# A Perceiver block on one core: where VectorE makes the lo halves of the exponentials in the second cross attention's loop

## The chip, the cores and the metric

The kernel runs on one core of one Trainium2 chip, as one program. The metric is the device time of one execution in microseconds (us), taken as the median of several runs. Five engines take part: TensorE (PE in the rows; its weight loads are PEld), VectorE (DVE), ScalarE (ACT), GpSimd (POOL) and SyncE (SP), each with its own queue of instructions that it works through in the order written. They wait for each other on semaphores.

## What is computed

Two layers of a Perceiver run one after the other, each with a cross attention from 8 batches of 64 latent tokens (256 wide) to 8 contexts of 1601 rows (192 wide), a self attention and a mixture of experts. The change lies in the second layer's cross attention:

```python
xn = layer_norm(x, g_x, b_x)                 # (8, 64, 256)
cn = layer_norm(context, g_c, b_c)           # (8, 1601, 192)
q = (xn @ Wq)  # 16 heads of 64
k = (cn @ Wk)
v = (cn @ Wv)
attn = softmax(q @ k^T / 8)                  # per batch and head: 64 x 1601
return (attn @ v) @ Wo
```

## The kernel before, in words

`stage_l1_cross` folds the key weights into the queries, so that a query of 192 values (64 queries x 16 heads = 1024 columns, two halves of 512) meets the normed context itself. Everything is kept as a float16 hi part and a float16 lo part (the rest), and products are made of both.

The stage's main block (`main` true, name "loop") has 8 turns, one for each batch b. A turn has 13 steps n, one for each tile of 128 context rows (the last has 65). In a turn two things are interleaved: the attention of batch b, and the preparation of batch b + 1 (statistics, norm, hi and lo halves, transposes, and the maximum score of each query over all rows, which becomes the shift under the exponential).

For the attention of b, step n:

- PE `score(n, c)`, c = 0 and 1: five matmuls of 512 columns each into one half of the PSUM tensor `psS` (L2853).
- ACT `exp(n, c)`: two activations of that half, one to `e32` in float32 (a view of `y`, L2909) and one to `eh` in float16 (L2910).
- DVE `lo_half(n, c)`: el = e32 - eh (L2961). It waits for `exp(n, c)`.
- PE `weigh(n - 1, c)`: twelve matmuls (L2867, L2869, L2871), which need eh and el of the step before.

For batch b + 1:

- DVE `stage0` (L2643, L2645), `stage1` (L2650) and `stage2` (L2946, L2947): moments, norm, lo parts of tiles; ACT makes the hi part between the last two (L2931).
- PE job `t` (L2817 to L2819) transposes a tile two steps later, and ACT takes it from PSUM (L2915, L2916).
- PE jobs `m{tile}.{c}` (L2831), one step later again: eight matmuls that fill the one bank of `psM` with the scores of 512 queries. DVE `take(job)` (L2954) reduces the bank to maxima in `tops` and frees it. There is one bank, so PE starts an `m` job only when DVE has done the take of the job before it.

Not every step has the same jobs, as 13 tiles are spread over 10 steps: steps 0, 1 and 2 have no `m` jobs, steps 3, 6 and 9 have four, and steps 4, 5, 7, 8, 10, 11 and 12 have two. PE's order within a step is: m job 0, score 0, transpose, m job 1, score 1, (transpose or m job 2), weigh 0, (m job 3), weigh 1. I call the m jobs of a step M0 to M3, their takes K0 to K3, the scores S0 and S1, the weighings W0 and W1, the lo halves L0 and L1. At a turn's end DVE reduces `tops` to the shift and PE spreads it (L2841).

Of the kernel before, what the change touches and what calls it, by code (L numbers as in the profile page):

```python
# [2587 lines left out]
def stage_l1_cross(core, ready, coming, after):  # L2588
# [20 lines left out]
    def tiles(k):  # L2609

        return [m for m in range(KT) if m * 10 // KT == k]
# [8 lines left out]
    with ExitStack() as ctx:  # L2620
# [19 lines left out]
        def stage0(dve, m, j):  # L2640

            dve.wait_ge(raw_loaded[m >= SPLIT], j * 16 + 16)
            dve.bn_stats(stats[:, m, :], raw[:, m, :]).then_inc(statted.sem, 1)  # L2643
            wait_apart(dve, statted.sem, statted.at(j, m), core.spare)
            dve.bn_aggr(aggr[:, m, :], stats[:, m, :]).then_inc(aggred.sem, 1)  # L2645

        def stage1(dve, m, j):

            dve.wait_ge(rooted.sem, rooted.at(j, m))
            dve.tensor_scalar(raw[:, m, :], raw[:, m, :], aggr[:, m, 0:1], rstd[:, m:m + 1],  # L2650
                              ALU.subtract, ALU.mult).then_inc(zeroed.sem, 1)
# [10 lines left out]
        with ExitStack() as inner:  # L2662
# [5 lines left out]
            with nc.Block() as block:  # L2668
                @block.sync
                def _(sp):  # L2670
                    for columns, name in ((gcol, "L1_xattn_g_c"), (bcol, "L1_xattn_b_c")):
                        values = d[name].rearrange("(k o) -> k o", o=1)
                        sp.dma_start(columns[:, 0:1], values[0:P, :]).then_inc(w_loaded, 16)
                        for half in halves:
                            sp.dma_start(columns[half, 1:2], values[P:CD, :]).then_inc(w_loaded, 16)
# [85 lines left out]
        for main in (False, True):  # L2761
            name = "loop" if main else "first"
            with ExitStack() as pctx, nc.Block() as block:
# [12 lines left out]
                def turns(eng, body):  # L2776
                    if not main:
                        body(None, 0, 0, 0)
                        return
                    for b in range(B):  # L2780
                        body(b, b + 1, (b + 1) % 2, b)
# [159 lines left out]
                @block.vector  # L2941
                def _(dve):
                    def stage2(m, j, slot):

                        dve.wait_ge(c_hi.sem, c_hi.at(j, m))
                        dve.tensor_tensor(ch[:, slot, m, VW:VW + CB], raw[:, m, P:CD], ch[:, slot, m, 1 + P:VW], ALU.subtract)  # L2946
                        dve.tensor_tensor(cl[:, slot, m, :], raw[:, m, :], ch[:, slot, m, 1:VW], ALU.subtract)\  # L2947
                            .then_inc(c_lo.sem, 1)

                    def take(job, turn):  # L2950
                        m, c = [int(v) for v in job[1:].split(".")]
                        keys = P if m < KT - 1 else TAIL
                        dve.wait_ge(bM.filled, bM.full(job, turn))
                        dve.tensor_reduce(tops[:, 4 * c:4 * c + 4, m],  # L2954
                                          bM.bank(job)[:, :].rearrange("p (g k) -> p g k", k=P)[:, :, 0:keys],
                                          AX.X, ALU.max).then_inc(bM.taken, 1)

                    def lo_half(n, c, b, s):
                        u, keys, e = 2 * n + c, (P if n < KT - 1 else TAIL), (s + n) % 2
                        dve.wait_ge(exped.sem, exped.at(b, u))  # L2960
                        dve.tensor_tensor(el[0:keys, e, c * 512:(c + 1) * 512], e32[0:keys, c, :],  # L2961
                                          eh[0:keys, e, c * 512:(c + 1) * 512], ALU.subtract).then_inc(e_split.sem, 1)

                    def body(b, j, slot, turn):
                        s = 1 - slot
                        for n in range(KT if main else KT + 2):
                            ms = m_jobs(n, main)
                            for job in ms[0:2]:
                                take(job, turn)
                            if main:  # L2970
                                for m in tiles(n):
                                    stage0(dve, m, j)
                                lo_half(n, 0, b, s)
                                for m in tiles(n - 1):
                                    stage1(dve, m, j)
                            for job in ms[2:]:
                                take(job, turn)
                            if main:
                                lo_half(n, 1, b, s)
                            for m in (tiles(n - 1) if main else [n] * (n < KT)):  # L2980
                                stage2(m, j, slot)

                        dve.wait_ge(bM.taken, bM.left(bM.names[-2], turn))
                        dve.tensor_reduce(top[:, :], tops[:, :, :], AX.X, ALU.max).then_inc(topped.sem, 1)
                        dve.wait_ge(topped.sem, topped.at(j, 0))
                        dve.tensor_scalar(shift[:, :, DH], top[:, :], -1.0, None, ALU.mult).then_inc(shifted.sem, 1)
                        if main:
                            dve.wait_ge(weighed.sem, weighed.at(b, KT - 1))
                            sums = psO[:, :].rearrange("p (k n) -> p k n", n=512)[:, :, 0:2 * VW]\
                                .rearrange("p k (g w) -> p k g w", w=VW)  # L2990
                            dve.reciprocal(rden[:, :].rearrange("p (k g) -> p k g", g=2), sums[:, :, :, 0])\
                               .then_inc(rdenned.sem, 1)
                            dve.wait_ge(rdenned.sem, rdenned.at(b, 0))
                            for part, cols in ((aA, slice(1, 1 + P)), (aB, slice(1 + P, VW))):
                                width = cols.stop - cols.start
                                ins = dve.tensor_tensor(
                                    part[:, bass.ds(b, 1), :, :].rearrange("p a (k g) w -> p (a k) g w", g=2),
                                    sums[:, :, :, cols],
                                    rden[:, :].rearrange("p (k g) -> p k g", g=2)[:, :, :, None]
                                    .to_broadcast([P, 4, 2, width]), ALU.mult)  # L3000
                            ins.then_inc(out_taken.sem, 1)

                    if main:
                        dve.sem_inc(exped.sem, exped.primed)
                        dve.sem_inc(e_split.sem, e_split.primed)
                        dve.sem_inc(weighed.sem, weighed.primed)
                        dve.sem_inc(out_taken.sem, out_taken.primed)
                    else:
                        dve.memset(shift[:, :, :], 0.0)
                        dve.memset(c5[DH:DH + 1, :, :, :], 1.0)  # L3010
                        dve.memset(ch[:, :, :, 0:1], 1.0).then_inc(made, 1)
                    dve.sem_inc(bT.taken, 1)
                    dve.sem_inc(bM.taken, 1)
                    turns(dve, body)


# [11 lines left out]
        job = lambda kind, g: JOBS.index((kind, g))  # L3028
# [271 lines left out]
```

## Time and profile before

| | |
|---|---|
| median of 3 runs | 1684.11 us (1682.45 to 1684.14) |
| profiled execution, its own time | 1681.03 us |
| its span in the trace | 1679.2 us |
| PE busy | 1449.4 us, 86% of the span |
| DVE busy | 1067.6 us, 64% |
| ACT busy | 811.1 us, 48% |
| mean granted clock of PE | 0.95 of full |

A busy time is a sum over a whole engine and all stages; which engine sets the pace in a stage has to be read from the waits and the order of time there. Matmuls are pipelined and their ends are modelled: the next one of a queue starts before the row of the last has ended, so what a job costs PE is the distance from its first row's start to that of the next job. The granted clock (PEclk) is 1.00 at 2.4 GHz and 0.50 at 1.2 GHz.

### The profile page before, as it was taken

How to read it: one execution, taken by the hardware profiler on the slowest of the kernel's cores; microseconds unless marked ns; L12 is line 12 of the kernel's file. 1: busy time of each engine (PE TensorE's matmuls, PEld its weight loads, DVE VectorE, ACT ScalarE, POOL GpSimd, SP SyncE). 2: the span in 40 equal slices, each digit the busy share in tenths (PEclk: the TensorE clock that was granted, in tenths of full speed). 3: DMA queues.
4: the chain of work that ended last, by engine and by line, in shares of the span. 5: the costliest groups of instructions: out<-in, count | busy, mean ns of one | idle time of the engine just before them, and what ended most of it. 6: DMA issues, size and time to landing. Idle time of an engine off the chain costs nothing. (4 is left out here: it accounts for less than half of the span.)

```text
span 1679.2 us, 41833 instructions
## 1 busy us (share of the span) xinstructions
PE 1449.4 (86%) x17005; PEld 1076.4 (64%) x17005; DVE 1067.6 (64%) x2538; ACT 811.1 (48%) x1550; POOL 315.0 (19%) x491
## 2 busy tenths in 40 slices
PE   3999999977876788689999999999999988985798
PEld 2777777753654773457677776767777645674697
DVE  4566666634666847766767676676767335577964
ACT  1666666633335525455555555555555324434621
POOL 1433333312321003011212111121211011211000
PEclk9999999987888998899999999999999989996999
DMA  2312311001125320001000010000000420034500
GB/s 82 90 49 73 121 45 49 7 5 30 26 88 167 105 82 0 17 16 31 19 15 18 15 32 13 21 18 15 18 16 2 151 50 14 14 101 140 174 2 14
DMA packets 57639, 81.59 MB, mean 49 GB/s; under 512 B 9336, under 2 KB 39100, under 8 KB 57452
## 3 DMA queue, kind: packets, MB, share of 16 engines
q1 hardware_dynamic: 57452, 78.93, 15.3%
q8 instruction: 138, 2.26, 0.6%
q14 instruction: 49, 0.40, 0.1%
HBM read 73.14 MB, written 0.52 MB: 44 GB/s over the span
## 5 line engine op out<-in xcount | busy, mean ns | idle before, releaser
L2909 ACT ACTIVATE y<-l1x_psS_loop 128x512 f32<-128x512 f32 (+1 forms) x208 | 124.1, 597 | 238.5 <-PE l1x_psS_loop L2853 229.8
L2954 DVE TENSOR_REDUCE l1x_tops<-l1x_psM_loop 128x4 f32<-128x512 f32 (+1 forms) x208 | 139.5, 670 | 109.1 <-PE l1x_psM_loop L2831 109.1
L2871 PE MATMUL l1x_psO_loop<-l1x_ch,l1x_el 128*128 128x193 f16 (+1 forms) x832 | 205.8, 247 | 0.0
L2867 PE MATMUL l1x_psO_loop<-l1x_ch,l1x_eh 128*128 128x193 f16 (+1 forms) x832 | 205.8, 247 | 0.0
L2869 PE MATMUL l1x_psO_loop<-l1x_cl,l1x_eh 128*128 128x192 f16 (+1 forms) x832 | 205.1, 246 | 0.0
L2961 DVE TENSOR_TENSOR l1x_el<-y,l1x_eh 128x512 f16<-128x512 f32 (+1 forms) x208 | 140.6, 679 | 40.2 <-ACT l1x_eh L2910 38.0
L2655 POOL TENSOR_SCALAR l1x_rstd<-l1x_aggr 128x1 f32<-128x1 f32 x117 | 38.7, 331 | 528.6 <-DVE l1x_aggr L2645 528.1
L2853 PE MATMUL l1x_psS_loop<-l1x_qAh,region 128*128 128x512 f16 (+1 forms) x416 | 124.7, 381 | 4.6 <-ACT l1x_eh L2910 2.3
L2831 PE MATMUL l1x_psM_loop<-region,l1x_qAh 128*128 128x128 f16 (+1 forms) x832 | 112.2, 217 | 19.0 <-DVE l1x_tops L2954 18.9
L764 ACT ACTIVATE l0x_e<-l0x_psS,l0x_rn 128x1024 f32<-128x1024 f32 x104 | 115.7, 1113 | 26.1 <-PE l0x_psS L651 24.8
L2910 ACT ACTIVATE l1x_eh<-l1x_psS_loop 128x512 f16<-128x512 f32 (+1 forms) x208 | 123.1, 592 | 0.0
L2831 PE MATMUL l1x_psM_loop<-region,l1x_qSB 128*128 128x128 f16 (+1 forms) x832 | 112.2, 217 | 0.0
L574 POOL TENSOR_TENSOR l0x_rn<-l0x_kss,minus_half 128x1 f32<-128x1 f32 x104 | 71.1, 683 | 214.7 <-DVE l0x_kss L807 214.7
L2831 PEld LDWEIGHTS l1x_psM_loop<-region,l1x_qAh 128*128 128x128 f16 x832 | 79.2, 97 | 32.9 <-issue 30.2
L752 ACT ACTIVATE l0x_ksq<-l0x_psP 128x256 f32<-128x256 f32 x104 | 39.6, 381 | 100.6 <-PE l0x_psP L628 100.6
L651 PE MATMUL l0x_psS<-l0x_qb,l0x_kh 64*128 64x256 f16 x832 | 87.4, 274 | 0.0
L2869 PEld LDWEIGHTS l1x_psO_loop<-l1x_cl,l1x_eh 128*128 128x128 f16 (+1 forms) x832 | 81.5, 98 | 5.8
L2867 PEld LDWEIGHTS l1x_psO_loop<-l1x_ch,l1x_eh 128*128 128x128 f16 (+1 forms) x832 | 81.5, 98 | 5.5
L800 DVE TENSOR_TENSOR l0x_ksum<-l0x_ksq 128x128 f32<-128x128 f32 x104 | 34.8, 335 | 74.2 <-ACT l0x_ksq L752 73.7
L2871 PEld LDWEIGHTS l1x_psO_loop<-l1x_ch,l1x_el 128*128 128x128 f16 (+1 forms) x832 | 81.3, 98 | 0.0
L2657 POOL TENSOR_TENSOR l1x_rstd<-l1x_rstd,minus_half 128x1 f32<-128x1 f32 x117 | 78.3, 670 | 9.8
L2831 PEld LDWEIGHTS l1x_psM_loop<-region,l1x_qSB 128*128 128x128 f16 x832 | 79.3, 97 | 1.0
(514 smaller groups left out, 4186.2 us busy)
## 6 DMA issues: line engine op xcount, KB each, us to landing
region<-in_c_l_experts SPq DMA_DIRECT2D x32, 512.0 KB, 4.8
region<-in_c_l_experts SPq DMA_DIRECT2D x36, 384.0 KB, 4.0
region<-in_c_ctx SPq DMA_DIRECT2D x9, 672.0 KB, 4.5
region<-in_c_ctx SPq DMA_DIRECT2D x9, 576.0 KB, 4.2
l0x_cA<-in_c_ctxT SPq DMA_DIRECT2D x24, 192.0 KB, 2.5
l0x_cB<-in_c_ctxT SPq DMA_DIRECT2D x48, 96.0 KB, 2.6
l0x_cA<-in_c_ctxT SPq DMA_DIRECT2D x8, 256.0 KB, 2.9
l0x_cB<-in_c_ctxT SPq DMA_DIRECT2D x16, 128.0 KB, 3.0
```

Of the source, the lines that this page charges most:

```text
L651: ins = pe.matmul(psS[:, g % 2, a, c * HQ * N:(c + 1) * HQ * N], k[part, g % 2, cols], qb[part, g // KT, q, c, :, :].rearrange("p h q -> p ...
L764: act.activation(e32[:, g % 2, :], psS[:, g % 2, :, :].rearrange("p a n -> p (a n)"), ACT.Exp, scale=rn[:, g % 2:g % 2 + 1]).then_inc(expe ...
L2657: pool.tensor_tensor(rstd[:, m:m + 1], rstd[:, m:m + 1], core.minus_half[:, 0:1], ALU.pow)\
L2831: ins = pe.matmul(ps[:, g * P:g * P + keys], lhs, ct[:, slot, m, x * P:x * P + keys], start=(i == 0), stop=(i == 1))
L2853: ins = pe.matmul(psS[0:keys, c * 512:(c + 1) * 512], x[0:rows, s, n, k:k + keys], q[0:rows, bass.ds(b, 1), c * 512:(c + 1) * 512].rearran ...
L2867: pe.matmul(psO[:, o:o + VW], eh[0:keys, e, cols], ch[0:keys, s, n, 0:VW], start=first, stop=False, skip_group_check=True)
L2869: pe.matmul(psO[:, o + 1:o + VW], eh[0:keys, e, cols], cl[0:keys, s, n, :], start=False, stop=False, skip_group_check=True)
L2871: ins = pe.matmul(psO[:, o:o + VW], el[0:keys, e, cols], ch[0:keys, s, n, 0:VW], start=False, stop=(n == KT - 1), skip_group_check=True)
L2909: act.activation(e32[0:keys, c, :], ps, ACT.Exp)
L2910: act.activation(eh[0:keys, e, c * 512:(c + 1) * 512], ps, ACT.Exp).then_inc(exped.sem, 1)
L2954: dve.tensor_reduce(tops[:, 4 * c:4 * c + 4, m], bM.bank(job)[:, :].rearrange("p (g k) -> p g k", k=P)[:, :, 0:keys], AX.X, ALU.max).then_ ...
L2961: dve.tensor_tensor(el[0:keys, e, c * 512:(c + 1) * 512], e32[0:keys, c, :], eh[0:keys, e, c * 512:(c + 1) * 512], ALU.subtract).then_inc( ...
```

## The change

In each step of the loop, DVE's queue is written in another order. Before: K0 and K1, `stage0`, L0, `stage1`, K2 and K3, L1, `stage2`. After: L0, K0, `stage0`, L1, the other takes, `stage1`, `stage2`. Nothing is added or taken away, no wait is changed, and the queues of PE, ACT, GpSimd and SyncE hold what they held. In the block before the loop (`main` false) the order stays.

```diff
                         for n in range(KT if main else KT + 2):
                             ms = m_jobs(n, main)
-                            for job in ms[0:2]:
+                            if main:
+                                lo_half(n, 0, b, s)
+                            for job in ms[0:1]:
                                 take(job, turn)
                             if main:
                                 for m in tiles(n):
                                     stage0(dve, m, j)
-                                lo_half(n, 0, b, s)
+                                lo_half(n, 1, b, s)
+                            for job in ms[1:]:
+                                take(job, turn)
+                            if main:
                                 for m in tiles(n - 1):
                                     stage1(dve, m, j)
-                            for job in ms[2:]:
-                                take(job, turn)
-                            if main:
-                                lo_half(n, 1, b, s)
                             for m in (tiles(n - 1) if main else [n] * (n < KT)):
                                 stage2(m, j, slot)
```

DVE's queue in step 9 of a turn, a step with four m jobs, before (`l1x_tops` is written by a take, `l1x_el` by a lo half):

```order
L2954 TENSOR_REDUCE l1x_tops<-l1x_psM_loop 128x4 x2
L2643 BN_STATS l1x_stats<-region 128x6
L2645 BN_AGGR l1x_aggr<-l1x_stats 128x2
L2961 TENSOR_TENSOR l1x_el<-y,l1x_eh 128x512
L2650 TENSOR_SCALAR region<-region,l1x_aggr,l1x_rstd 128x192
L2954 TENSOR_REDUCE l1x_tops<-l1x_psM_loop 128x4 x2
L2961 TENSOR_TENSOR l1x_el<-y,l1x_eh 128x512
L2946 TENSOR_TENSOR l1x_ch<-region,l1x_ch 128x64
L2947 TENSOR_TENSOR l1x_cl<-region,l1x_ch 128x192
```

The same step on DVE now:

```order
L2961 TENSOR_TENSOR l1x_el<-y,l1x_eh 128x512
L2954 TENSOR_REDUCE l1x_tops<-l1x_psM_loop 128x4
L2643 BN_STATS l1x_stats<-region 128x6
L2645 BN_AGGR l1x_aggr<-l1x_stats 128x2
L2961 TENSOR_TENSOR l1x_el<-y,l1x_eh 128x512
L2954 TENSOR_REDUCE l1x_tops<-l1x_psM_loop 128x4 x3
L2650 TENSOR_SCALAR region<-region,l1x_aggr,l1x_rstd 128x192
L2946 TENSOR_TENSOR l1x_ch<-region,l1x_ch 128x64
L2947 TENSOR_TENSOR l1x_cl<-region,l1x_ch 128x192
```

L0 has moved ahead of K0, and L1 ahead of K1, K2 and K3. DVE's queue in step 10, a step with two m jobs, before:

```order
L2954 TENSOR_REDUCE l1x_tops<-l1x_psM_loop 128x4 x2
L2961 TENSOR_TENSOR l1x_el<-y,l1x_eh 128x512
L2650 TENSOR_SCALAR region<-region,l1x_aggr,l1x_rstd 128x192
L2961 TENSOR_TENSOR l1x_el<-y,l1x_eh 128x512
L2946 TENSOR_TENSOR l1x_ch<-region,l1x_ch 128x64
L2947 TENSOR_TENSOR l1x_cl<-region,l1x_ch 128x192
```

And step 10 on DVE now:

```order
L2961 TENSOR_TENSOR l1x_el<-y,l1x_eh 128x512
L2954 TENSOR_REDUCE l1x_tops<-l1x_psM_loop 128x4
L2961 TENSOR_TENSOR l1x_el<-y,l1x_eh 128x512
L2954 TENSOR_REDUCE l1x_tops<-l1x_psM_loop 128x4
L2650 TENSOR_SCALAR region<-region,l1x_aggr,l1x_rstd 128x192
L2946 TENSOR_TENSOR l1x_ch<-region,l1x_ch 128x64
L2947 TENSOR_TENSOR l1x_cl<-region,l1x_ch 128x192
```

The two takes, which stood together ahead of both lo halves, now stand each behind one.

## Rows read from the trace of the kernel before

**Rows 1.** PE by stretches (us; stretch, length, busy and matmuls, granted clock, DMA share, GB/s)

```profile
721.50:1308.00 586.50, 557.13 (x5576) 1.00 0.06 17
1101.09:1154.80 53.71, 51.03 (x535) 1.00 0.09 25
1144.34:1149.56 5.22, 5.22 (x56) 1.00 0.01 3
1119.35:1126.65 7.30, 6.32 (x71) 1.00 0.34 94
1154.80:1160.45 5.65, 5.65 (x64) 1.00 0.02 3
```

**Rows 2.** Whom PE waited for in the loop: us in total, times, longest

```profile
PE l1x_psM_loop L2831 <- DVE l1x_tops L2954: 18.9, 24, 1.0
PE l1x_psT_loop L2817 <- ACT region L2916: 7.4, 23, 0.6
PE l1x_psS_loop L2853 <- ACT l1x_eh L2910: 2.3, 8, 1.1
```

**Rows 3.** Order of time on PE, step 10 of one turn (start, length)

```profile
1144.34 0.22 PE L2831 MATMUL l1x_psM_loop<-region,l1x_qAh 128*128 128x128 f16 x1
...
1144.78 0.59 PE L2853 MATMUL l1x_psS_loop<-l1x_qAh,region 128*128 128x512 f16 x2
...
1145.64 0.38 PE L2853 MATMUL l1x_psS_loop<-l1x_q,region 65*128 65x512 f16 x1
1145.86 0.22 PE L2817 MATMUL l1x_psT_loop<-ident,l1x_ch 128*128 128x128 f16 x1
...
1146.03 0.22 PE L2831 MATMUL l1x_psM_loop<-region,l1x_qAh 128*128 128x128 f16 x1
...
1147.34 0.38 PE L2853 MATMUL l1x_psS_loop<-l1x_q,region 65*128 65x512 f16 x1
1147.56 0.25 PE L2867 MATMUL l1x_psO_loop<-l1x_ch,l1x_eh 128*128 128x193 f16 x1
...
1149.56 0.22 PE L2831 MATMUL l1x_psM_loop<-region,l1x_qAh 128*128 128x128 f16 x1
```

**Rows 4.** Order of time on ACT, then DVE, behind the same step's second score

```profile
1147.84 0.60 ACT L2909 ACTIVATE y<-l1x_psS_loop 128x512 f32<-128x512 f32 x1
1148.33 0.59 ACT L2910 ACTIVATE l1x_eh<-l1x_psS_loop 128x512 f16<-128x512 f32 x1
...
1148.96 0.69 DVE L2961 TENSOR_TENSOR l1x_el<-y,l1x_eh 128x512 f16<-128x512 f32 x1 [0.70 <-ACT l1x_eh L2910]
1149.57 0.22 DVE L2946 TENSOR_TENSOR l1x_ch<-region,l1x_ch 128x64 f16<-128x64 f32 x1
```

**Rows 5.** Order of time on DVE and PE: K1, then M2, then K2, step 3

```profile
1106.08 0.69 DVE L2954 TENSOR_REDUCE l1x_tops<-l1x_psM_loop 128x4 f32<-128x512 f32 x1
...
1106.91 0.22 PE L2831 MATMUL l1x_psM_loop<-region,l1x_qAh 128*128 128x128 f16 x1 [0.97 <-DVE l1x_tops L2954]
...
1107.55 0.69 DVE L2954 TENSOR_REDUCE l1x_tops<-l1x_psM_loop 128x4 f32<-128x512 f32 x1 [0.79 <-PE l1x_psM_loop L2831]
```

**Rows 6.** PE by stretches around pauses of 2.4 to 2.7 us in other stages

```profile
427.80:437.90 10.10, 9.59 (x139) 0.50 0.01 2
1308.09:1310.51 2.42, 0.00 (x0) 1.00 0.00 0
1310.51:1311.80 1.29, 1.29 (x12) 1.00 0.28 41
1311.80:1315.20 3.40, 3.13 (x14) 0.50 0.97 286
1586.62:1589.16 2.54, 0.00 (x0) 1.00 0.00 0
1589.16:1592.00 2.84, 2.84 (x48) 1.00 0.01 3
```

**Rows 7.** First and last of 13 pauses of PE of 2.4 to 3.3 us

```profile
428.31 0.90 PE L1120 MATMUL l0a_psA<-ident,l0a_qk 128*128 128x128 f32 x3 [2.65 <-DVE l0a_qk L1317]
...
1595.19 0.61 PE L1617 MATMUL l1f_psX<-region 128*128 128x128 f16 x4 [3.19 <-DVE region L1882]
```

## The prediction, made before the changed kernel ran

> **What bounds the kernel now.** I first read PE by stretches, and in it the loop: 586.5 us of the 1679.2 us span, of which PE is busy 557.1, at a granted clock of 1.00 [rows 1]. So within the loop there are at most some 30 us in which PE does nothing. The view of waits says who holds PE up there: the takes (L2954), 18.9 us in 24 pauses of at most 1.0 us, then two small ones of 7.4 and 2.3 us behind ACT [rows 2]. The reader should see two things: PE is the bound of this stage, and the only wait of any size is the one for the single bank of `psM`, which DVE's takes free.
>
> The order of time shows how tightly that bank sits in PE's queue. In step 10 the distances from job to job are M0 0.44, S0 1.08, transpose 0.17, M1 0.45, S1 1.08, and W0 with W1 2.00 us (1147.56 to 1149.56); together 5.22 us without a pause [rows 3]. M1 starts only 1.69 us behind M0 (1144.34 to 1146.03). It can, because K0 runs during S0: it waits for nothing but M0.
>
> **The change, part by part.** The same instructions run; only DVE's order differs. So there is no term for added or removed work, and the whole question is what now stands ahead of what.
>
> K0 now stands behind L0. L0 waits for exp(n, 0), and this for S0, which PE does behind M0. M1 needs K0. So what ran beside S0 is now behind it, in a chain of four engines' steps. Its links, from rows:
>
> - M0 to S0 0.44; S0's start to its modelled end 1.24 (1144.78 to 1145.64 + 0.38) [rows 3];
> - score's end to ACT's start 0.12 (1147.34 + 0.38 = 1147.72, then 1147.84); ACT's start to the lo half's start 1.12 (to 1148.96); the lo half's start to DVE's next instruction 0.61 (1149.57) [rows 3, 4];
> - a take's start to the m job that waits for it 0.83 (1106.08 to 1106.91); an m job's start to its own take 0.64 (1107.55) [rows 5].
>
> From M0 at 0: S0 0.44 to 1.68, exp at 1.80, L0 at 2.92, K0 at 3.53, M1 at 4.36. Before, M1 stood at 1.69. PE has only the transpose (0.17) to fill this, and waits about 2.5 us, as W0 stands behind M1 and S1 in its queue.
>
> The second half repeats it: K1 stands behind L1, and L1 behind exp and S1. S1 starts at 4.80, ends at 6.04, L1 7.28, K1 7.89, and the next step's M0 at 8.72. The weighings cover most of this second delay: they issue from 5.88 to 7.88. So a step with two m jobs takes 2 x 4.36 = 8.72 us, PE pausing twice, 2.5 and then some 0.7 us.
>
> In a step with four m jobs M2 stands ahead of W0 and needs K1, so the second delay is not covered: PE is free from 6.04 and M2 comes at 8.72, a pause of 2.7 us. W0 (half of 2.00) ends its issue at 10.16, K2 starts at 9.36 and lets M3 go at 10.19, W1 follows, K3 starts at 10.83 and the next M0 at 11.66. Before, such a step took 7.30 us, its one pause included [rows 1].
>
> The turn: steps 3 to 11 hold three steps of four jobs and six of two. Before they take 53.71 us (1101.09 to 1154.80) [rows 1]. After: 3 x 11.66 + 6 x 8.72 = 87.3, that is 33.6 more. Step 12 has m jobs of 65 rows: its K0 delays M1 by the same mechanism, from 1.32 behind M0 to 3.9, and the spread of the shift, 5.65 us behind M0 before [rows 1], comes at 8.2. This adds 2.6. Steps 0 to 2 have no takes. There L0 and L1 move only ahead of `stage0` and `stage1`; these hand on to POOL and ACT work that is wanted a step later, and I cost them at nothing (a transpose would be late by 0.1 us if their cover were gone, 0.8 in 8 turns). `stage1` and `stage2` now stand behind the last take: in the 8.72 us step the lo parts are ready about 10 us behind M0, and the transpose that wants them comes at 8.72 + 0.44 + 1.08 = 10.2. That fits barely, and if not the transpose falls into a pause that is there anyway. Sum: 36.2 us a turn, 8 turns, **289 us**.
>
> **The clock.** In the loop the granted clock was 1.00 with pauses of at most 1.0 us [rows 1, 2]. New are pauses of 2.4 to 2.7 us: 10 first ones (steps 3 to 12) and 3 second ones a turn, 104 in all. The trace has pauses of this length elsewhere: behind that of 2.42 us at 1308.09 the clock fell at 1311.80 to the 1.2 GHz level for 3.4 us; behind that of 2.54 at 1586.62 it stayed at 2.4 GHz [rows 6]. I counted every pause of 2.4 to 3.3 us that began at the full level: 13, the first of 2.66 ahead of the matmul at 428.31 and the last of 3.18 ahead of that at 1595.19 [rows 7]. Behind 9 of them the clock fell within 4 us of the pause's start. Seven of the nine stretches at the lower level lasted 3.3 to 3.4 us, two 10 (one of these is 427.80 to 437.90 [rows 6]). At half the clock, 3.4 us of work delays PE by 1.7 us. That goes onto the chain where it hits S0, S1 or M1, and onto PE's own queue where it hits the weighings, which have only 0.7 us of slack. Since a fall lengthens the next jobs and so shortens the next pause, I take fewer falls than 9 in 13: 6 in 10, 62 falls. 62 x 1.7 = **105 us**. Bounds: no falls, 0; one after each pause, 104 x 1.7 = 177.
>
> The Trainium skill bears on this (TensorE: Matmul & The Clock Gate, section "A second HAM failure mode: psum-queue depth-cycling"): a kernel whose PE idles a little between groups of matmuls at each pass through PSUM banks sees its clock go back and forth, and loses throughput. By that rule the falls come and the sum is 394; a reader who trusts only that the loop is at 1.00 today would stop at 289.
>
> Sum: 289 + 105 = 394 us on the profiled execution's own 1681.0 us, which makes 2075. The median of the runs before is 1684.1, 3.1 above that execution (0.2%), so I say **2078 us**.
>
> **Rivals.**
>
> *The stalls come, the falls don't.* For it: 4 of 13 pauses had none behind them, and each pause here is followed by 1.5 us of work or more. It gives 1681 + 289 = 1970. Chance 0.15, for 1940 to 2020.
>
> *More clock is lost.* Falls after every pause, or stretches of 10 us, as two of nine were: 1681 + 289 + 177 = 2147 and above. Against it: at half the clock PE catches fewer pauses. Chance 0.10 for 2125 to 2220.
>
> *Less stall than I count.* The four-engine chain has seven links, each from one row; if DVE got to K0 sooner by a third, a step would gain 2.4 instead of 3.5 us: about 1880. The links agree across the turn, so chance 0.05.
>
> *The lo halves were what held things up, and the kernel is not slower.* Made first, they let the weighings and the next exponentials go earlier. Place: the 24 pauses of [rows 2]; their price, 18.9 us, would be given back: 1663. Against it: all 24 wait for a take, none for a lo half, and takes now come later. It decides if K0 starts by 0.86 us behind M0 (so that M1 can go at 1.69); I find 3.53. It would need a second bank of `psM`. Chance 0.05 with everything else that ends at or below the old time, and with the change being without effect (the rows of DVE's order speak against that: L0 does stand first).
>
> **How the numbers follow.** Likeliest (stalls and falls, 2020 to 2125): 0.65. The range takes in the case without falls and leaves out the heavy clock and the two last: 1960 to 2130. A difference under 0.2% (3.4 us) is about what a measurement of this kernel cannot tell from none. Slower by more 0.95, within it 0.02, faster by more 0.03.
>
> **What the profile after would show.** PE's wait of L2831 for L2954 grows from 18.9 us in 24 pauses to some 250 to 320 in about 150 or more; within a step M1 starts near 4.4 us behind M0 and a step with two jobs takes 8.7 us where the clock is 1.00. DVE's idle time moves: L2961 waits for ACT longer than before (each lo half now waits out its exp), L2954 hardly at all for its first job. The turn grows from 73 to 109 us without falls, to about 122 with them. PEclk in the loop drops from 1.00 to between 0.70 and 0.85. The stages outside the loop keep their times. I am wrong if M1 doesn't wait (then nothing happens), if the pauses are there but PEclk stays at 1.00 (then 1970), or if the low stretches hit only work with slack.

## The result and the profile after

| | before | after |
|---|---|---|
| median | 1684.11 us (1682.45 to 1684.14, 4 runs) | 2076.68 us (2075.45 to 2078.99, 4 runs) |
| span in the trace | 1679.2 us | 2077.2 us |
| the loop (8 turns) | 586.5 us | 982.2 us |
| PEclk in the loop | 1.00 | 0.84 |
| a turn, mean of 7 distances | 73.0 us | 122.9 us |

The ratio is 1.2336, with a 95% interval of 1.2314 to 1.2357. The profiled execution took 2078.99 us by itself. Of the 398.0 us by which the span grew, 395.7 lie in the loop.

PE by stretches in the changed kernel, the columns as in [rows 1]:

```profile
721.00:1703.20 982.20, 694.95 (x5575) 0.84 0.04 10
1184.14:1192.87 8.73, 5.54 (x55) 1.00 0.00 1
```

The loop runs the same matmuls (5576 before, 5575 recorded now). The second row is a step 10, which took 5.22 us in [rows 1] and now takes 8.73, PE idle for 3.2 of it.

Whom PE waited for there, the view of [rows 2]:

```profile
PE l1x_psM_loop L2831 <- DVE l1x_tops L2954: 280.3, 129, 2.7
PE l1x_psS_loop L2853 <- ACT l1x_eh L2910: 2.4, 8, 1.1
PE l1x_psT_loop L2817 <- DVE l1x_cl L2947: 2.3, 8, 0.6
PE l1x_psT_loop L2817 <- ACT region L2916: 1.5, 6, 0.2
```

18.9 us in 24 pauses have become 280.3 in 129, and the longest, which was 1.0, is now 2.7. The order of time of that step 10 on PE shows where, beside [rows 3]:

```profile
1184.14 0.22 PE L2831 MATMUL l1x_psM_loop<-region,l1x_qAh 128*128 128x128 f16 x1
1184.58 0.59 PE L2853 MATMUL l1x_psS_loop<-l1x_qAh,region 128*128 128x512 f16 x2
1185.66 0.22 PE L2817 MATMUL l1x_psT_loop<-ident,l1x_ch 128*128 128x128 f16 x1
...
1188.50 0.22 PE L2831 MATMUL l1x_psM_loop<-region,l1x_qAh 128*128 128x128 f16 x1 [2.51 <-DVE l1x_tops L2954]
...
1188.95 0.59 PE L2853 MATMUL l1x_psS_loop<-l1x_qAh,region 128*128 128x512 f16 x2
...
1190.03 0.25 PE L2867 MATMUL l1x_psO_loop<-l1x_ch,l1x_eh 128*128 128x193 f16 x1
...
1192.87 0.22 PE L2831 MATMUL l1x_psM_loop<-region,l1x_qAh 128*128 128x128 f16 x1 [0.68 <-DVE l1x_tops L2954]
```

M1 comes 4.36 us behind M0 where it came 1.69 behind it. DVE in the same microseconds, in order of time:

```profile
1187.06 0.69 DVE L2961 TENSOR_TENSOR l1x_el<-y,l1x_eh 128x512 f16<-128x512 f32 x1 [2.65 <-ACT l1x_eh L2910]
1187.67 0.69 DVE L2954 TENSOR_REDUCE l1x_tops<-l1x_psM_loop 128x4 f32<-128x512 f32 x1
...
1191.43 0.69 DVE L2961 TENSOR_TENSOR l1x_el<-y,l1x_eh 128x512 f16<-128x512 f32 x1 [3.07 <-ACT l1x_eh L2910]
1192.04 0.69 DVE L2954 TENSOR_REDUCE l1x_tops<-l1x_psM_loop 128x4 f32<-128x512 f32 x1
```

DVE sat idle for 2.65 us because the instruction at the head of its queue waited for ACT. For the last 2.3 us of it M0's scores lay ready in `psM`: a take can start 0.64 us behind its m job [rows 5], here at 1184.78. That is the change in one row.

The clock, in a step 3 of the same turn, PE by stretches:

```profile
1102.88:1105.54 2.66, 0.16 (x3) 1.00 0.00 0
1105.54:1108.96 3.42, 3.15 (x13) 0.50 0.00 0
1108.96:1112.38 3.42, 1.01 (x15) 1.00 0.00 0
1112.38:1115.78 3.40, 3.40 (x27) 0.50 0.00 0
```

Behind each of the step's two pauses (2.5 and 2.7 us) the clock stood at 1.2 GHz for 3.4 us. The step took 14.7 us (M0 1101.18 to the next M0 1115.91) where the chain at the full clock gives 11.66. In all, there are 104 pauses of 2.4 to 2.7 us in the loop; behind 58 of them PEclk fell within 4 us of the pause's start, and it stood low for 314 us in all. (One more fall of 3.4 us, at the loop's very start, stands in the trace of the kernel before too and is not counted here or below.)

### The profile page after: what moved, and what is told of

Its sections match the earlier page's. It is cut to its first block and busy times, and to the rows that moved or that the text cites. A ratio compares the mean times of both kernels' runs of the same rounds, so it can differ in the third digit from the quotient of the medians.

```text
span 2077.2 us, 41833 instructions
## 1 busy us (share of the span) xinstructions
PE 1587.6 (76%) x17005; PEld 1156.5 (56%) x17005; DVE 1076.7 (52%) x2538; ACT 817.2 (39%) x1550; POOL 300.6 (14%) x491
## 5 line engine op out<-in xcount | busy, mean ns | idle before, releaser
L2831 PE MATMUL l1x_psM_loop<-region,l1x_qAh 128*128 128x128 f16 (+1 forms) x832 | 130.7, 237 | 280.7 <-DVE l1x_tops L2954 280.3
L2831 PEld LDWEIGHTS l1x_psM_loop<-region,l1x_qAh 128*128 128x128 f16 x832 | 87.4, 108 | 322.8 <-ACT region L2916 190.9
L2867 PE MATMUL l1x_psO_loop<-l1x_ch,l1x_eh 128*128 128x193 f16 (+1 forms) x832 | 237.7, 286 | 0.0
L2869 PE MATMUL l1x_psO_loop<-l1x_cl,l1x_eh 128*128 128x192 f16 (+1 forms) x832 | 235.7, 283 | 0.0
L2871 PE MATMUL l1x_psO_loop<-l1x_ch,l1x_el 128*128 128x193 f16 (+1 forms) x832 | 234.5, 282 | 0.0
L2831 PE MATMUL l1x_psM_loop<-region,l1x_qSB 128*128 128x128 f16 (+1 forms) x832 | 132.0, 239 | 0.0
L2931 ACT ACTIVATE l1x_ch<-region 128x192 f16<-128x192 f32 x117 | 40.7, 364 | 219.7 <-DVE region L2650 217.9
L2867 PEld LDWEIGHTS l1x_psO_loop<-l1x_ch,l1x_eh 128*128 128x128 f16 (+1 forms) x832 | 96.1, 115 | 9.6 <-issue 3.2
L2853 PE MATMUL l1x_psS_loop<-l1x_q,region 65*128 65x512 f16 (+1 forms) x208 | 93.0, 447 | 0.0
L2853 PE MATMUL l1x_psS_loop<-l1x_qSB,region 128*128 128x512 f16 (+1 forms) x208 | 90.7, 436 | 0.0
L2853 PE MATMUL l1x_psS_loop<-l1x_qAl,region 128*128 128x512 f16 (+1 forms) x208 | 88.7, 427 | 0.0
L2831 PEld LDWEIGHTS l1x_psM_loop<-region,l1x_qSB 128*128 128x128 f16 x832 | 88.4, 108 | 0.3
```

The source lines that it names most:

```text
L2831: ins = pe.matmul(ps[:, g * P:g * P + keys], lhs, ct[:, slot, m, x * P:x * P + keys], start=(i == 0), stop=(i == 1))
L2853: ins = pe.matmul(psS[0:keys, c * 512:(c + 1) * 512], x[0:rows, s, n, k:k + keys], q[0:rows, bass.ds(b, 1), c * 512:(c + 1) * 512].rearran ...
L2867: pe.matmul(psO[:, o:o + VW], eh[0:keys, e, cols], ch[0:keys, s, n, 0:VW], start=first, stop=False, skip_group_check=True)
L2869: pe.matmul(psO[:, o + 1:o + VW], eh[0:keys, e, cols], cl[0:keys, s, n, :], start=False, stop=False, skip_group_check=True)
L2871: ins = pe.matmul(psO[:, o:o + VW], el[0:keys, e, cols], ch[0:keys, s, n, 0:VW], start=False, stop=(n == KT - 1), skip_group_check=True)
```

## The experiments

All were compared with runs of the kernel before on the same chip: median 1682.05 us for experiments 1 to 4, 1681.82 for 5 to 8.

**1 and 2: each half of the change alone.** `e1_first` keeps L0 ahead of K0 and leaves the rest of DVE's queue as it was before. Against the kernel before:

```diff
+                            if main:
+                                lo_half(n, 0, b, s)
                             for job in ms[0:2]:
                                 take(job, turn)
-                            if main:
-                                for m in tiles(n):
-                                    stage0(dve, m, j)
-                                lo_half(n, 0, b, s)
-                                for m in tiles(n - 1):
-                                    stage1(dve, m, j)
+                            for m in tiles(n) if main else []:
+                                stage0(dve, m, j)
+                            for m in tiles(n - 1) if main else []:
+                                stage1(dve, m, j)
                             for job in ms[2:]:
                                 take(job, turn)
```

> Only L0 stands ahead of K0; K1 follows K0 at once and L1 stands where it stood before the change. My theory: M1 still starts near 4.4 us behind M0, but K1 now runs beside S1 and the next M0 has no second wait, so a step with two m jobs takes 7.9 us at full clock (8.7 with the whole change) and one with four 9.3. The pauses of 2.5 us stay, and with them the falls of the clock. A turn of 97 us without falls, 109 with them; 1970 us in all (1940 to 2000), 1871 if the clock does not fall. A theory in which the second half of the change (L1 ahead of the other takes) is what costs expects under 1720.

Measured: 1966.34 us, ratio 1.1695 (1.1670 to 1.1721), a turn of 108.9 us, 60 falls of the clock. A step with two m jobs at the full clock took 7.9 to 8.1 us. The first half alone makes 284 us of the 393.

`e2_second` puts K0 back in front and leaves L1 ahead of K1. `stage1` too stays where the change put it, behind the last take, which the expectation does not mention. Against the changed kernel:

```diff
+                            for job in ms[0:1]:
+                                take(job, turn)
+                            for m in tiles(n) if main else []:
+                                stage0(dve, m, j)
                             if main:
                                 lo_half(n, 0, b, s)
-                            for job in ms[0:1]:
-                                take(job, turn)
                             if main:
-                                for m in tiles(n):
-                                    stage0(dve, m, j)
                                 lo_half(n, 1, b, s)
                             for job in ms[1:]:
                                 take(job, turn)
-                            if main:
-                                for m in tiles(n - 1):
-                                    stage1(dve, m, j)
+                            for m in tiles(n - 1) if main else []:
+                                stage1(dve, m, j)
```

> Only L1 stands ahead of K1; K0 comes first in the step as before the change. My theory: M1 starts 1.7 us behind M0 again; K1 waits for S1's exponentials and comes near 5.2 us, the next M0 (or, in a step with four, M2) near 6.1. The weighings cover most of it in a step with two m jobs (6.2 us against 5.2), not in one with four (9.1 us against 7.3), whose pause of 2.7 us is the only long one of the step. A turn of 85 us without falls of the clock, 89 with some 2 a turn; about 1805 us (1765 to 1835). A theory in which the two halves cost the same expects some 1880.

Measured: 1803.98 us, ratio 1.0725 (1.0691 to 1.0758), a turn of 88.3 us. It has 24 long pauses, all of 2.7 us and all ahead of M2 in the steps with four m jobs, and 21 falls, more than the 16 I counted on. In the steps with two, the weighings hide most of the wait, as expected. The halves are far from equal in price although they move the same instruction by the same kind of step. What differs is the work that PE has for the wait: ahead of M1 stands only the transpose, ahead of the next M0 in a step with two m jobs stand both weighings. The first half so has 80 long pauses and 60 falls, the second 24 and 21. Their sum, 284 + 122, is near the whole; the 122 hold the late `stage1` as well, whose price in this kernel was not taken by itself.

**3 and 4: the clock by itself.** A bank of PSUM had to be freed for this. The control `e5_three_o` is the changed kernel with that done:

```diff
-                psS, psO = (bank("psS", 2), bank("psO", 4)) if main else (None, None)
+                psS, psO = (bank("psS", 2), bank("psO", 3)) if main else (None, None)
...
-                            cols, o = slice(g * P, (g + 1) * P), g // 2 * 512 + g % 2 * VW
+                            cols, o = slice(g * P, (g + 1) * P), min(g // 2, 2) * 512 + g % 2 * VW
```

> The changed kernel with psO in three banks in place of four: head groups 6 and 7 are weighed onto the place of 4 and 5, so their sums are mixed and the output is not the reference's; the number of matmuls is the same, and VectorE's division at a turn's end is made in two pieces. The control for the two runs that use the freed bank. Expected: as the changed kernel, 2077 us, within 8.

Measured: 2076.10 us, ratio 1.2358 (1.2318 to 1.2397). The edit is free.

`e4_fillers` gives PE work that nobody needs in its long pauses:

```diff
                             for k in range(max(len(work), len(ms), len(ts))):
+                                if main and k in (1, 2) and k < len(ms):
+                                    for _ in range(9):
+                                        pe.matmul(psF[:, 0:512], core.ident16[:, :], qAh[:, 0, 0:512], start=True, stop=True)
                                 if k < len(ms):
                                     side(ms[k], b, j, slot, turn)
```

> As the control with psO in three banks (groups 6 and 7 mixed into 4 and 5), and PE does nine matmuls of 512 columns into the freed bank, which nobody reads, ahead of M1, and ahead of M2 in steps that have it: 1.95 us of work where it pauses 2.5 to 2.7 us. My theory of the clock: the granted clock in the loop goes back to 0.98 to 1.00, the stalls of the chain stay, and the kernel with MORE work for PE is faster: 1970 us (1955 to 1990), a turn of 109 us. If the falls of the clock cost nothing, it stays at 2077; if the fillers delay M1 it is slower.

Measured: 1974.90 us, ratio 1.1752 (1.1724 to 1.1780), with 1872 more instructions than the control (936 matmuls and their weight loads). PE over most of its loop, by stretch:

```profile
725.00:1595.00 870.00, 771.97 (x6460) 1.00 0.04 11
```

Its waits on PE, over the loop:

```profile
PE l1x_psM_loop L2832 <- DVE l1x_tops L2958: 91.8, 152, 1.0
```

There is no fall in this stretch, and none in the rest of the loop. M1 comes 4.36 to 4.37 us behind M0 in all 72 cases (steps 3 to 11 of 8 turns), so the fillers held nothing up. The control over the same stretch, with PE at 0.85:

```profile
725.00:1595.00 870.00, 615.24 (x4962) 0.85 0.04 11
```

So the falls cost 2076.1 - 1974.9 = 101 us, and the stalls alone, with the clock held up, 1974.9 - 1682.1 = 293 us.

**5 and 6: a second bank for the maxima.** `e3_two_banks` keeps the changed order on DVE and gives the freed bank to `psM`:

```diff
-                banks = (1, 1) if main else (2, 4)
+                banks = (1, 2) if main else (2, 4)
...
     def free(self, name, turn=0):
+        if self.cycle:
+            return turn * len(self.names) + max(self.names.index(name), 1)
...
-                          m_names(main), banks[1])
+                          m_names(main), banks[1], cycle=main)
```

> DVE's order as changed, psO in three banks as in the control (groups 6 and 7 mixed into 4 and 5), and the freed bank given to psM, so that an m job waits for the take before last. My theory: the wait that costs is the one for the single bank, so with two M1 goes at 1.7 us again although K0 still stands behind L0; only M3 of a four-job step still waits for K1 (8.15 us against 7.3). A turn of 77 us, 1711 us (1695 to 1730), clock 1.00. If the order on DVE itself is what costs (late stage1, late takes, a busier ACT), it stays near 2077.

Measured: 1710.94 us, ratio 1.0176 (1.0150 to 1.0201), PEclk 1.00, a turn of 76.6 us. That is 29 us above the kernel before; against two banks with the old order (the next run) it is 51. So the very order of DVE that costs 393 us with one bank costs 51 with two. This is the run that settles the cause: most of the cost is not the order by itself, and not a busier DVE or ACT, but the wait for the only bank. Whom PE waited for in the loop, the first two lines:

```profile
PE l1x_psM_loop L2834 <- DVE l1x_tops L2957: 33.8, 48, 1.0
PE l1x_psT_loop L2820 <- DVE l1x_cl L2950: 9.5, 32, 0.6
```

The time came as forecast, and so did a step with four m jobs, 8.16 us (1041.93 to 1050.09), but not by the mechanism that the expectation gives. M3's wait for K1, up to 0.7 us, is one part of it. M2 waits as well, up to 1.0 us for K0, and the transposes wait for the lo parts that `stage2` makes late, so that a step with two m jobs takes 5.7 us (median) in place of 5.2.

`e6_two_banks_old` has the two banks with the order of before:

> DVE's order of before, psO in three banks (groups 6 and 7 mixed into 4 and 5), two banks for psM. It shows what the second bank is worth without the change: PE's 24 pauses for a take go, 18.9 us, and little else: 1661 us (1655 to 1668). The two-bank run of the changed order stands some 50 us above it by my theory, which is M3's wait for K1.

Measured: 1659.90 us, ratio 0.9862 (0.9835 to 0.9889). No wait for a take is left. Against it the two-bank run of the changed order is 51 us longer. By the distances between the starts of PE's jobs, summed over the 8 turns, M2 comes 23 us later in all, M3 19 and the transposes 10 (the loops of the two profiled executions differ by 52), where the expectation had put all of it down to M3.

**7: stage1 late, the lo halves where they were.**

```diff
+                            for m in tiles(n) if main else []:
+                                stage0(dve, m, j)
                             if main:
-                                for m in tiles(n):
-                                    stage0(dve, m, j)
                                 lo_half(n, 0, b, s)
-                                for m in tiles(n - 1):
-                                    stage1(dve, m, j)
                             for job in ms[2:]:
                                 take(job, turn)
                             if main:
                                 lo_half(n, 1, b, s)
+                            for m in tiles(n - 1) if main else []:
+                                stage1(dve, m, j)
```

> The order of before, but stage1 stands behind K2, K3 and L1, where the change put it; the lo halves stay behind K0 and K1. It tells what the third part of the move costs by itself, which I had costed at nothing because it falls into pauses: with PE not pausing elsewhere the lo parts, and with them stage2, come later than the transpose that follows wants them, up to 0.8 us a step: 2.7 us a turn, about 1704 us (1685 to 1715). If its cover holds here too, it is the time of before.

Measured: 1706.35 us, ratio 1.0153 (1.0130 to 1.0175). The size came as expected, the place did not. It is not the transpose that is held up most but again M1. DVE in order of time, and then the first matmuls of M0 and M1 beside it on PE:

```profile
1120.12 0.37 DVE L2650 TENSOR_SCALAR region<-region,l1x_aggr,l1x_rstd 128x192 f32<-128x192 f32 x1
1120.92 0.23 DVE L2946 TENSOR_TENSOR l1x_ch<-region,l1x_ch 128x64 f16<-128x64 f32 x1 [0.43 <-ACT l1x_ch L2931]
1121.07 0.35 DVE L2947 TENSOR_TENSOR l1x_cl<-region,l1x_ch 128x192 f16<-128x192 f32 x1
1121.34 0.69 DVE L2954 TENSOR_REDUCE l1x_tops<-l1x_psM_loop 128x4 f32<-128x512 f32 x1
...
1119.75 0.22 PE L2831 MATMUL l1x_psM_loop<-region,l1x_qAh 128*128 128x128 f16 x1
...
1122.17 0.22 PE L2831 MATMUL l1x_psM_loop<-region,l1x_qAh 128*128 128x128 f16 x1 [0.35 <-DVE l1x_tops L2954]
```

With `stage1` last, `stage2` has to wait for ACT's hi part right behind it, and the next step's K0 stands behind that wait. K0 starts 1.59 us behind M0, and M1 2.42 us, where it was 1.69 [rows 3]. PE's waits for takes rise from 18.9 us in 24 pauses to 30.7 in 64. That view counts only time behind the modelled end of the last matmul; by the distances between starts, M1 comes 30 us later in all over the loop, M3 7 us earlier, and the loop grows by 23. In the changed kernel the same delay is there and costs nothing, since K0 stands behind L0, which is later still.

**8: a take moved the other way.** The 24 pauses of [rows 2] are all M3 waiting for K2. `e7_third_early` puts K2 ahead of L0 in the kernel before:

```diff
                             for job in ms[0:2]:
                                 take(job, turn)
+                            for m in tiles(n) if main else []:
+                                stage0(dve, m, j)
+                            for job in ms[2:3]:
+                                take(job, turn)
                             if main:
-                                for m in tiles(n):
-                                    stage0(dve, m, j)
                                 lo_half(n, 0, b, s)
-                                for m in tiles(n - 1):
-                                    stage1(dve, m, j)
-                            for job in ms[2:]:
+                            for m in tiles(n - 1) if main else []:
+                                stage1(dve, m, j)
+                            for job in ms[3:]:
                                 take(job, turn)
```

> The order of before with one thing moved the other way: K2 stands ahead of L0 and stage1, not behind them (K0, K1, stage0, K2, L0, stage1, K3, L1, stage2); nothing left out. My theory: the 24 pauses of up to 1.0 us, all ahead of M3, which waits for K2, shrink to some 0.1 us: 2.2 us a turn, 1664 to 1669 us. A rival: the lo halves, half a microsecond later, hold up ACT's next exponentials or the transposes, and the gain is lost: 1682.

Measured: 1664.97 us, ratio 0.9905 (0.9886 to 0.9924), nothing left out: faster than both kernels. Its waits on PE:

```profile
PE l1x_psT_loop L2817 <- ACT region L2916: 7.4, 23, 0.6
...
PE l1x_psS_loop L2853 <- ACT l1x_eh L2910: 2.3, 8, 1.1
```

The line for L2831 is gone, and the others are those of before. A turn takes 70.8 us in place of 73.0.

## Why the prediction came out, point by point

- **The bound.** That PE paces the loop and the single bank of `psM` is its tightest wait was right, and experiment 5 shows it from the other side.
- **The chain, 4.36 us from M0 to M1 and 8.72 for a step with two m jobs.** Measured 4.36 and 8.73. It is made of links that each stood in the trace before, in other places, and in the step 10 shown above they have the lengths of before (S1's modelled end to L1 1.24 us, L0 to K0 0.61, K0 to M1 0.83). With the clock held up, a step with four m jobs took 11.70 us (experiment 4) against 11.66.
- **289 us for the stalls.** 293 with the clock held at the full level (experiment 4). There are 104 long pauses, as counted.
- **105 us for the clock.** 101 by the difference of experiments 3 and 4. But both of its factors were off, and in opposite directions. The number of falls, 58, was near my 62. They lasted longer than the 3.4 us that I took for each: 37 did, 8 lasted 6.8 us and 13 lasted 10.2, 314 us in all, where I had 62 x 3.4 = 211. And a microsecond at the lower level cost less than the 0.5 of my sum: in the control, from which the 101 us are taken, 59 falls kept the clock low for 297 us, and 101 / 297 = 0.34. The waits show why at least in part: slower work ahead of an m job fills time in which PE would have waited for a take, and of the 152 pauses at the full clock (experiment 4) the control keeps 132. With the true length and my price the term would have been 157 us and the forecast some 50 too high. So the 105 came out by luck: the two errors cancelled, and the sum is a better forecast than this step of it deserves. PEclk in the loop is 0.84, where it was 1.00. The Trainium skill (TensorE: Matmul & The Clock Gate, section "A second HAM failure mode: psum-queue depth-cycling") tells of a kernel in which short idle times of PE between groups of matmuls, at each pass through the PSUM banks, make the clock go back and forth. The trace agrees for pauses of 2.4 to 2.7 us; with the 24 of up to 1.0 us in the kernel before it stayed at 1.00.
- **Steps 0 to 2 and the late stage1, costed at nothing.** The first transpose of step 2 now waits for DVE, 2.3 us in 8 pauses, and starts 3.6 us later in all; the second starts as much sooner behind it, as its wait for ACT shrinks (the line behind ACT fell from 7.4 us in 23 pauses to 1.5 in 6). So steps 0 to 2 did cost nothing, but DVE's part of the way to the transposes had less cover than I thought. That the late `stage1` is hidden was right, but only because a larger stall covers it: without that stall it costs 24 us (experiment 7), and with a second bank the transposes that wait for it cost 10 (experiments 5 and 6).
- **The number of pauses.** I said about 150 or more; there are 129 in the view of waits. Where the clock is low the weighings take longer and the second pause in a step can go; with the clock held up there are 152 (experiment 4).
- **The rivals.** No clock loss (1970) is refuted by 58 falls and by experiment 4. Of the heavier loss (2147 and above) one half came, as 21 of the 58 low stretches were longer than 3.4 us, but not the time. Less stall than counted, and lo halves as the thing that held PE up, are refuted by the order of time: all 24 pauses of L2831 in [rows 2] ended with a take, and the order of time shows M1 at 4.36 us wherever the clock is at its full level.

## What to carry to other kernels

An in-order queue makes each instruction wait for what the one before it waits for. Before moving an instruction forward, ask what it waits for, and who waits for the ones it now stands ahead of: here a subtraction whose result is needed only in the next step was put in front of the reduction that frees the only buffer of the busiest engine. Price such a move by the chain through all engines, with links read from the trace, and then ask whether the new pauses are long enough to pull the matmul clock down. The same reading turned round gave 1%: the only long wait of the m jobs pointed at one take, and that take could go ahead of a lo half and `stage1`.

## What the runs showed of the hardware

- PE with more work finished sooner: nine unneeded matmuls in each long pause took 101 us off the kernel (2076.1 to 1974.9), by keeping the granted clock at 2.4 GHz.
- Pauses of 2.7 us ahead of M2 were followed by a fall, within 4 us of the pause's start, in 21 of 24 cases (experiment 2), those of 2.4 to 2.5 us in 60 of 80 (experiment 1), and with both kinds mixed 58 of 104 (the changed kernel). Why some pauses had a fall behind them and others of the same length had none stays open here. Pauses of up to 1.0 us, 152 of them in experiment 4, had none.
- At the lower level a score job took 2.3 us in place of 1.24 (step 3 of the changed kernel, 1106.36 to the end of its last matmul at 1108.70), close to twice.
